# Two batch norms and the start of the attention projections: work moved between VectorE and GpSimd, signals cut finer, first groups reordered

## The chip, the core and the metric

The kernel runs as one program on one core of a Trainium2 chip. The core has five engines that each run their own instruction queue: TensorE (PE, matmuls and transposes into PSUM), VectorE (DVE), ScalarE (ACT), GpSimd (POOL) and SyncE (SP, which issues the DMAs). They meet only at semaphores: an instruction adds to a counter when it ends, and another engine's queue stops until a counter has reached a value. The metric is the device time of one execution in microseconds; lower is better.

## The reference, cut to what matters

`x` holds 128 graphs of 64 nodes with 256 features. Four layers follow each other, each as `x = layernorm(x + layer(x))`. Layer 0 is a graph convolution with windowed LSTMs, layer 3 a spectral filter. The change lies in layer 1 and the start of layer 2:

```python
# layer 1: graph convolution with two batch norms over all 8192 rows
agg = jnp.einsum('nm,bmd->bnd', A_hat, features)
h   = jax.nn.relu(_batchnorm(agg.reshape(-1, d) @ W1.T + b1, g1, be1))   # 512 channels
out = _batchnorm(h @ W2.T + b2, g2, be2)                                 # 256 channels
# layer 2: edge attention
Xq, Xv = H @ W_lin.T, H @ W_val.T
# edges (src, dst), softmax over the edges of one src node
```

A batch norm needs the mean and the variance of each channel over all 8192 rows before any row can go on, so each of the two is a point at which every group of rows has to be finished. Beside it the kernel sorts the 512 edges by source node. The rank of each edge is turned into a 0/1 permutation matrix (`perm`, 4 blocks of 128x512: a comparison of a counting row with the rank), and the source and target nodes into 0/1 matrices (`hot`, 8 blocks of 128x64); TensorE multiplies them.

## The kernel before, in words

The order of the work on every engine is written out by hand in `convolution_and_projections`, one function per engine (`on_sync`, `on_gpsimd`, `on_scalar`, `on_vector`, `on_tensor`). The 8192 rows are worked on as 16 groups of 512 (`GROUPS`, `LAST` = 15); a group has 4 tiles of 128 rows (`TILES`), 2 chunks of 128 input channels (`C`) and 4 chunks of hidden channels (`HC`). Matrix products are done as three passes of high and low parts (`product`, lines 470 to 475), so most matmuls in a trace carry line 473, 474 or 475.

**The convolution loop** (16 turns). PE mixes the nodes of a group (`ps_mix`, `mix`), transposes the rows of a group three turns ahead while there are any (`transposes`), and multiplies by W1 (`ps_hid`, signal `proj` per chunk). ACT copies the mix (line 829, `axh`), scales a later group's rows, and evicts the four hidden chunks with the bias (line 822, `hid`). DVE subtracts the copy from the mix to get the low part (line 966, `axl`), which PE needs for the product with W1; it then adds the residual rows and takes their statistics (`rows_in`), does from turn 3 on five steps of a serial recurrence of 63 (`ev.step`, lines 364 and 365, needed only in a later stage), and takes the statistics of the hidden chunks of the group before (`hidden_stats`, line 961). After the loop DVE takes the statistics of group 15 and then aggregates all four chunks (line 992).

**First batch norm.** After the mix of the last group POOL makes, in one serial chain, four `perm` blocks (line 756), each followed by two `hot` blocks (line 758), and then two sums of `hot` (lines 760 and 761), and signals `placed`. Behind them in its queue is `batch_norm` (lines 768 to 776), which waits for the aggregates. PE waits for `placed`, multiplies with `perm` (lines 1125, 1126, 1129) and signals `sorted_`. ACT waits for the batch norm and for `sorted_` before the first relu (line 855); the relu writes over the place of `perm`.

**The second product** (16 turns): relu on ACT, low parts on DVE and POOL (lines 1020 to 1026 and 783), product with W2 on PE, eviction in two halves on ACT (`drain`, line 847), statistics on DVE (`output_stats`, line 1015). `drain` signals once for both halves.

**Second batch norm and projections.** After the aggregates (line 1043) POOL does `batch_norm` again; ACT scales a group's output in two halves (`output_scaled`, line 876, one signal for both), PE transposes it (`transposes_of_output`, line 510), DVE adds the residual and takes statistics (`rows_out`), POOL turns them into scale and shift (`n2.params`, lines 2201 to 2213), ACT scales the rows (`n2.scale`, line 2218), PE transposes back (`transposes_back`, line 508), ACT and DVE split the result into high and low (`xt_hi` line 883, `xt_lo` line 1053), and PE multiplies by the query and value weights, 48 matmuls a group (`ps_q`, `ps_v`), which ACT and DVE evict (`queries`, `values`). PE's queue has, in turn g of this loop, `transposes_back(g + 1)`, `transposes_of_output(g + 3)`, and then the 48 matmuls of group g.

The whole stage ends with a barrier of all engines, and the scores of the edges begin after it.

Of the kernel before, what the change touches and what calls it, by code (L numbers as in the profile page):

```python
# [9 lines left out]
P = 128  # L10
# [454 lines left out]
def group_of(t, g):  # L465

    return t[:, g]
# [101 lines left out]
def convolution_and_projections(nc, sem, c, m, ev, before, hT, hidB, x, x1, x2, w1t, bn1, w2t, bn2, wq_t, wv_t, src_col, dst_col,  # L569
# [12 lines left out]
    with ExitStack() as ctx:  # L582
# [18 lines left out]
        with ExitStack() as tail_a:  # L601
# [23 lines left out]
            "vector_chain", "ranked", "pool_chain", "placed", "sorted", "spread", "by_node", "at", "runs", "product", "runs_copied", "adj_row", "log"))  # L625
        e_mask, ev_chain = sem("e_mask_chain"), sem("ev_pivot_chain")
        bn_chain, bn1_ready, bn2_ready = sem("bn_chain"), sem("bn1_ready"), sem("bn2_ready")
# [79 lines left out]
        def on_gpsimd(pool):  # L707
# [44 lines left out]
            pool.wait_ge(mix, GROUPS * C)  # L752
            pool.wait_ge(ranked, 1)
            s = Seq(pool, e_pool)
            for k in range(EC):
                s.after(p.tensor_scalar(perm[:, k, :], count[:, :], rank[:, k:k + 1], None, ALU.is_equal))
                for n in range(2):
                    s.after(p.tensor_scalar(hot[:, k, n, :], count[:, 0:N], col[:, n, k:k + 1], None, ALU.is_equal))
# [6 lines left out]
            def batch_norm(par, power, ready):  # L765
# [10 lines left out]
                p.tensor_tensor(par[:, :, 7], par[:, :, 2], q, ALU.subtract).then_inc(ready, 1)  # L776
            pool.wait_ge(bn, GROUPS + 1)
            batch_norm(par1, n1.power[:, :], bn1_ready)
# [35 lines left out]
        def on_scalar(act):  # L814
# [29 lines left out]
            def drain(g):  # L844
                act.wait_ge(used, (g + 1) * HC)
                for k in range(C):
                    i = a.activation(group_of(hT, g)[:, k], ps_hid[:, g % 2 * C + k], ACT.Identity, bias=par2[:, k, 0:1])
                i.then_inc(out, 1)
            act.wait_ge(bn1_ready, 1)
# [22 lines left out]
            def output_scaled(g):  # L872
                if g >= 2:
                    act.wait_ge(tr1, g - 1)
                for k in range(C):
                    i = a.activation(o_s[g % 2][:, k], group_of(hT, g)[:, k], ACT.Identity, bias=par2[:, k, 7:8], scale=par2[:, k, 6:7])
                i.then_inc(o_scaled, 1)

# [17 lines left out]
            for g in range(GROUPS):  # L896
                if g:
                    queries(g - 1)
                if g + 1 < GROUPS:
                    xt_hi(g + 1)  # L900
                if g + 2 < GROUPS:
                    n2.scale(a, act, rows(hidB, g + 2), g + 2)
                if g + 4 < GROUPS:
                    output_scaled(g + 4)
# [32 lines left out]
        def on_vector(dve):  # L937
# [20 lines left out]
            def hidden_stats(g):  # L958
# [3 lines left out]
                i.then_inc(bn, 1)  # L962
            for g in range(GROUPS):
                for ch in range(C):
                    dve.wait_ge(axh, g * C + ch + 1)
                    v.tensor_tensor(ax[1][:, ch], ps_mix[:, ch], ax[0][:, ch].bitcast(F32), ALU.subtract).then_inc(axl, 1)
# [7 lines left out]
                if g >= 3:  # L974
                    for j in range(5 * (g - 3), min(5 * (g - 2), N - 1)):
                        ev.step(v, pivots, j)
# [7 lines left out]
                if g == 2:  # L984
                    edge_rank(e, 3)
                    dve.sem_inc(ranked, 1)
                if g:
                    hidden_stats(g - 1)
            hidden_stats(LAST)
            dve.wait_ge(bn, GROUPS)  # L990
            for k in range(HC):
                i = v.bn_aggr(par1[:, k, 3:5], stats1[:, k, :, :].rearrange("p a b -> p (a b)"))
            i.then_inc(bn, 1)
# [18 lines left out]
            def output_stats(g):  # L1012
                dve.wait_ge(out, g + 1)
                for k in range(C):
                    i = v.bn_stats(stats2[:, k, g, :], group_of(hT, g)[:, k])
                i.then_inc(bno, 1)
# [44 lines left out]
            for g in range(GROUPS):  # L1061
                if g:
                    values(g - 1)
                if g + 1 < GROUPS:
                    xt_lo(g + 1)
                if g + 3 < GROUPS:
                    rows_out(g + 3)
# [20 lines left out]
        def on_tensor(pe):  # L1088
# [8 lines left out]
            for g in range(GROUPS):  # L1097
# [22 lines left out]
                if g == 0:  # L1120
                    transposes(3)

            pe.wait_ge(placed, 1)
            for k in range(EC):
# [8 lines left out]
            for g in range(GROUPS):  # L1133
                if g >= 2:
                    pe.wait_ge(out, g - 1)
                if g == 0:
# [22 lines left out]
            def transposes_of_output(g):  # L1159
                pe.wait_ge(o_scaled, g + 1)  # L1160
                if g:
                    pe.wait_ge(n2.summed, g)
                transpose_group(t, ps_tr, o_s[g % 2], c["ident"][:, :]).then_inc(tr1, 1)

# [11 lines left out]
            for g in range(GROUPS):  # L1176
                if g + 1 < GROUPS:
                    transposes_back(g + 1)
# [3 lines left out]
                if g:  # L1182
                    pe.wait_ge(qd, g)
                    pe.wait_ge(vd, g)
                else:
                    pe.wait_ge(out, GROUPS)
                for r in range(TILES):
                    f = slice(r * P, (r + 1) * P)
                    for n, dst in enumerate((ps_q, ps_v)):
# [1438 lines left out]
```

## Time and profile before

| | |
|---|---|
| median of 3 runs | 2024.41 us (2022.40 to 2024.45) |
| profiled execution | 2021.84 us, of it 2020.0 us span |
| convolution loop, first product with W1 to last | 1160.6 to 1313.6 us from the span's start |
| second product with W2 | 1326.8 to 1425.2 us |
| projections | 1452.8 to 1570 us |

The profile page gives each engine's busy time, a row of 40 slices of the span (how busy each engine was, and the clock granted to TensorE), the chain of work that ended last, and groups of instructions with the idle time ahead of them. The timeline lists single instructions: start, duration, engine, line, operation, output<-input, shape, count of merged ones, and in brackets the idle time of that engine ahead of it with what ended it. TensorE's clock has two levels, 1.2 and 2.4 GHz; a granted clock of 0.50 is the lower, 1.00 the higher. Times are microseconds from the start of the span.

### The profile page before, as it was taken

What the parts mean: (1) busy time and instruction counts of PE and PEld (TensorE: products, weight loads), DVE (VectorE), ACT (ScalarE), POOL (GpSimd) and SP (SyncE); (2) the same over time, 40 slices, a digit from 0 to 9 for tenths busy, and PEclk for the clock granted to TensorE, in tenths of its full rate; (3) what the DMA queues carried; (4) which work ended last, traced back from release to release, by engine and by line L of the source; (5) the groups of instructions that cost most, each with busy time, mean ns of one, the idle gap of its engine ahead of it and who ended that gap; (6) DMA issues with size and microseconds to landing.
All of it is one profiled execution on the core that took longest, in us unless ns stands there. A gap on an engine that the chain in (4) does not pass through costs nothing. (4 is left out here: it accounts for less than half of the span.)

```text
span 2020.0 us, 32199 instructions
## 1 busy us (share of the span) xinstructions
PE 1907.2 (94%) x11545; PEld 1612.8 (80%) x11545; DVE 1519.1 (75%) x3995; ACT 1134.7 (56%) x1755; POOL 659.6 (33%) x1676
## 2 busy tenths in 40 slices
PE   7999999999999999999999989989699899689996
PEld 7888888888899999987788778867599434479895
DVE  6888875676577677888888879868565588889575
ACT  5555555454454544444444467657575698457575
POOL 2444431332333340000000066466443000107675
PEclk9999999999999999999999999989799999899898
DMA  3111001000000000000000043112221000014022
GB/s 117 32 32 64 1 1 42 1 19 24 1 1 1 1 1 1 21 22 0 1 1 1 21 152 105 43 63 84 69 68 63 1 1 1 11 33 131 19 74 84
DMA packets 61534, 71.13 MB, mean 35 GB/s; under 512 B 3767, under 2 KB 55102, under 8 KB 61374
## 3 DMA queue, kind: packets, MB, share of 16 engines
q1 hardware_dynamic: 61374, 69.07, 10.5%
q8 instruction: 91, 1.49, 0.3%
q14 instruction: 69, 0.57, 0.1%
HBM read 43.90 MB, written 25.17 MB: 34 GB/s over the span
## 5 line engine op out<-in xcount | busy, mean ns | idle before, releaser
L2014 ACT ACTIVATE l_gates<-l_acc,l_b 128x512 f32<-128x512 f32 (+1 forms) x408 | 240.0, 620 | 91.4 <-PE l_acc L475 89.5
L473 PE MATMUL l_acc<-l_x_hi,l_w1x_hi 128*128 128x336 f32 (+1 forms) x544 | 187.2, 344 | 2.2 <-ACT l_gates L2014 2.2
L475 PE MATMUL l_acc<-l_x_lo,l_w1x_hi 128*128 128x336 f32 (+1 forms) x544 | 188.3, 346 | 0.0
L474 PE MATMUL l_acc<-l_x_hi,l_w1x_lo 128*128 128x336 f32 (+1 forms) x544 | 188.0, 346 | 0.0
L473 PE MATMUL l_acc<-l_x_hi,l_w0x_hi 128*128 128x512 f32 x464 | 181.1, 390 | 5.0 <-ACT l_gates L2014 5.0
L474 PE MATMUL l_acc<-l_x_hi,l_w0x_lo 128*128 128x512 f32 x464 | 180.6, 389 | 0.0
L475 PE MATMUL l_acc<-l_x_lo,l_w0x_hi 128*128 128x512 f32 x464 | 180.6, 389 | 0.0
L1902 ACT ACTIVATE l_x_hi<-hT 128x512 fp32r<-128x512 f32 (+1 forms) x112 | 82.6, 789 | 165.7 <-PE l_acc L475 165.7
L2021 ACT ACTIVATE l_gates<-l_cell 128x512 f32<-128x512 f32 (+1 forms) x112 | 63.7, 569 | 194.6 <-DVE l_cell L2073 158.7
L244 POOL TENSOR_TENSOR bi_shifted<-bi_shifted 32x126 f32<-32x126 f32 (+61 forms) x62 | 18.0, 290 | 421.2 <-DVE bi_shifted L231 421.2
L1247 ACT ACTIVATE leaky<-sc_g 128x1024 f32<-128x1024 f32 x128 | 121.1, 1031 | 21.8 <-PE sc_g L1361 21.4
L473 PE MATMUL l_acc<-l_h_hi,l_w0h_hi 128*128 128x512 f32 x320 | 126.1, 394 | 5.0 <-DVE l_h_lo L2085 5.0
L475 PE MATMUL l_acc<-l_h_lo,l_w0h_hi 128*128 128x512 f32 x320 | 126.0, 394 | 0.0
L474 PE MATMUL l_acc<-l_h_hi,l_w0h_lo 128*128 128x512 f32 x320 | 125.6, 392 | 0.0
L2201 POOL TENSOR_TENSOR n_tmp<-n_stats 128x4 f32<-128x4 f32 x64 | 13.3, 208 | 328.4 <-DVE n_stats L2189 327.2
L473 PEld LDWEIGHTS l_acc<-l_x_hi,l_w1x_hi 128*128 128x128 f32 x544 | 103.0, 189 | 11.0 <-ACT l_gates L2014 2.5
L2218 ACT ACTIVATE hT<-hT,n_shift,n_rstd 128x256 f32<-128x256 f32 x192 | 99.4, 590 | 21.0 <-POOL n_shift L2213 21.0
L474 PEld LDWEIGHTS l_acc<-l_x_hi,l_w1x_lo 128*128 128x128 f32 x544 | 102.9, 189 | 8.5
L475 PEld LDWEIGHTS l_acc<-l_x_lo,l_w1x_hi 128*128 128x128 f32 x544 | 102.8, 189 | 8.6
L473 PEld LDWEIGHTS l_acc<-l_x_hi,l_w0x_hi 128*128 128x128 f32 x464 | 87.1, 188 | 24.0 <-ACT l_gates L2014 6.2
L2070 DVE TENSOR_TENSOR l_gates<-l_gates 128x512 f32<-128x512 f32 (+1 forms) x72 | 43.9, 610 | 79.4 <-ACT l_gates L2014 77.8
L475 PEld LDWEIGHTS l_acc<-l_x_lo,l_w0x_hi 128*128 128x128 f32 x464 | 87.1, 188 | 18.2
(521 smaller groups left out, 6159.1 us busy)
## 6 DMA issues: line engine op xcount, KB each, us to landing
xin<-in_x_t SPq DMA_DIRECT2D x16, 512.0 KB, 3.6
hidB<-in_x SPq DMA_DIRECT2D x16, 512.0 KB, 5.0
x<-hT SPq DMA_DIRECT2D x16, 512.0 KB, 3.2
hidB<-x SPq DMA_DIRECT2D x16, 512.0 KB, 3.8
x<-hidB SPq DMA_DIRECT2D x16, 512.0 KB, 2.9
attention_residual<-x SPq DMA_DIRECT2D x16, 512.0 KB, 3.9
out_x<-hT SPq DMA_DIRECT2D x16, 512.0 KB, 2.9
l_rawx<-in_wih SPq DMA_DIRECT2D x4, 1024.0 KB, 5.4
```

The costliest lines, as they stand in the source:

```text
L244: s.after(g.tensor_tensor(prod, vb[:, lo:].unsqueeze(1).to_broadcast([self.Q, 2, w]), self.p[k % 2][:, 2:4].unsqueeze(2).to_broadcast([sel ...
L473: t.matmul(out, left[0], right[0], start=start, stop=False)
L474: t.matmul(out, left[1], right[0], start=False, stop=False)
L475: return t.matmul(out, left[0], right[1], start=False, stop=stop)
L1247: a.activation(leaky[b % RING][:, :, :], ps_g[b % GATHERS][:, :, :], ACT.Prelu, alpha=SLOPE).then_inc(leaked, 1)
L1902: i = nc.scalar.activation(as_windows(xs[s % 2][0][:, ch, 0:bg * nw], nw), cols(p, bg, nw, group, k, ch), ACT.Copy)
L2014: i = a.activation(gates[:, j, q, 0:n], acc[:, j, q, 0:n], FUNC[q], bias=b[:, o:o + 1])
L2021: a.activation(tcell[:, j, 0:n], cell[:, j, 0:n], TANH).then_inc(tc, 1)
L2070: v.tensor_tensor(i_, i_, g_, ALU.mult)
L2201: s.add(p.tensor_tensor(apart, even[:, :, 1], odd[:, :, 1], ALU.subtract))
L2218: i = a.activation(rows[:, r, :], rows[:, r, :], ACT.Identity, bias=self.shift[:, g, r:r + 1], scale=self.rstd[:, g, r:r + 1])
```

## The change

1. The `perm` comparisons go from POOL to DVE, behind the loop and ahead of the statistics of group 15; a new signal `permuted` is waited for by PE ahead of `placed`. POOL's chain keeps `hot` and the two sums.
2. On DVE the statistics of group 14 go to the head of turn 15, and those of group 15 are taken chunk by chunk, each followed by that chunk's aggregate. The recurrence takes six steps a turn, so that it ends in turn 13.
3. `drain` and `output_scaled` signal each half; `output_stats` and `transposes_of_output` wait for each half.
4. At the start of the projections PE does not transpose group 1 back ahead of the product of group 0, but in the middle of it; ACT scales group 2 before `xt_hi(1)`, and DVE does `rows_out(3)` before `xt_lo(1)`.

```diff
 on_gpsimd
             pool.wait_ge(mix, GROUPS * C)
-            pool.wait_ge(ranked, 1)
             for k in range(EC):
-                s.after(p.tensor_scalar(perm[:, k, :], count[:, :], rank[:, k:k + 1], None, ALU.is_equal))
                 for n in range(2):
                     s.after(p.tensor_scalar(hot[:, k, n, :], ...))
...
-            pool.wait_ge(bn, GROUPS + 1)
+            pool.wait_ge(bn, GROUPS + HC)
 on_scalar
             def drain(g):
-                    i = a.activation(group_of(hT, g)[:, k], ps_hid[...], ...)
-                i.then_inc(out, 1)
+                    a.activation(group_of(hT, g)[:, k], ps_hid[...], ...).then_inc(out, 1)
             def output_scaled(g):
-                    i = a.activation(o_s[g % 2][:, k], ...)
-                i.then_inc(o_scaled, 1)
+                    a.activation(o_s[g % 2][:, k], ...).then_inc(o_scaled, 1)
             for g in range(GROUPS):
                 if g:
                     queries(g - 1)
+                else:
+                    n2.scale(a, act, rows(hidB, 2), 2)
                 if g + 1 < GROUPS:
                     xt_hi(g + 1)
-                if g + 2 < GROUPS:
+                if g and g + 2 < GROUPS:
                     n2.scale(a, act, rows(hidB, g + 2), g + 2)
 on_vector
             for g in range(GROUPS):
+                if g == LAST:
+                    hidden_stats(g - 1)
...
-                    for j in range(5 * (g - 3), min(5 * (g - 2), N - 1)):
+                    for j in range(6 * (g - 3), min(6 * (g - 2), N - 1)):
                         ev.step(v, pivots, j)
...
-                if g:
+                if 0 < g < LAST:
                     hidden_stats(g - 1)
-            hidden_stats(LAST)
-            dve.wait_ge(bn, GROUPS)
+            dve.wait_ge(mix, GROUPS * C)
+            for k in range(EC):
+                v.tensor_scalar(perm[:, k, :], count[:, :], rank[:, k:k + 1], None, ALU.is_equal).then_inc(permuted, 1)
             for k in range(HC):
+                dve.wait_ge(hid, LAST * HC + k + 1)
+                v.bn_stats(stats1[:, k, LAST, :], hidden_chunk(LAST, k)).then_inc(bn, 1)
+                dve.wait_ge(bn, LAST + k + 1)
                 i = v.bn_aggr(par1[:, k, 3:5], ...)
...
             def output_stats(g):
-                dve.wait_ge(out, g + 1)
                 for k in range(C):
+                    dve.wait_ge(out, g * C + k + 1)
...
                 if g:
                     values(g - 1)
+                else:
+                    rows_out(3)
                 if g + 1 < GROUPS:
                     xt_lo(g + 1)
-                if g + 3 < GROUPS:
+                if g and g + 3 < GROUPS:
                     rows_out(g + 3)
 on_tensor
+            pe.wait_ge(permuted, EC)
             pe.wait_ge(placed, 1)
...
             def transposes_of_output(g):
-                pe.wait_ge(o_scaled, g + 1)
...
-                transpose_group(t, ps_tr, o_s[g % 2], ...).then_inc(tr1, 1)
+                for k in range(C):
+                    pe.wait_ge(o_scaled, g * C + k + 1)
+                    for r in range(TILES):
+                        i = t.transpose(ps_tr[:, r, k * P:(k + 1) * P], o_s[g % 2][:, k, r * P:(r + 1) * P], ...)
+                i.then_inc(tr1, 1)
...
             for g in range(GROUPS):
-                if g + 1 < GROUPS:
+                if g and g + 1 < GROUPS:
                     transposes_back(g + 1)
                 if g + 3 < GROUPS:
                     transposes_of_output(g + 3)
...
                 for r in range(TILES):
+                    if g == 0 and r == TILES // 2:
+                        transposes_back(1)
```

## Rows read from the trace of the kernel before

**Rows 1.** The page, busy time of each engine, share of the span, instructions.
```profile
PE 1907.2 (94%) x11545; PEld 1612.8 (80%) x11545; DVE 1519.1 (75%) x3995; ACT 1134.7 (56%) x1755; POOL 659.6 (33%) x1676
```

**Rows 2.** Timeline of the convolution loop: DVE in turns 12 and 13.
```profile
1280.02 0.69 DVE L966 TENSOR_TENSOR ax<-c_mix,ax 128x512 fp32r<-128x512 f32 x1 [0.46 <-ACT ax L829]
...
1283.20 0.14 DVE L364 RECIPROCAL ev_inverse<-ev_pivot 128x1 f32<-128x1 f32 x1
...
1285.72 1.29 DVE L961 BATCH_NORM_STATS2 bn_stats<-hT 128x6 f32<-128x512 f32 x2
...
1288.11 0.68 DVE L966 TENSOR_TENSOR ax<-c_mix,ax 128x512 fp32r<-128x512 f32 x1
```

**Rows 3.** Timeline of the loop: PE at the product of turn 4.
```profile
1206.27 0.47 PE L473 MATMUL c_hid<-ax,wa_hi 128*128 128x512 f32 x1 [0.96 <-DVE ax L966]
```

**Rows 4.** Stretches: length, PE, PEld, DVE, ACT, POOL busy (instructions), granted clock, DMA, GB/s.
```profile
1319.60:1321.00 1.40, 1.37 (x3) 1.16 (x4) 0.00 (x0) 0.00 (x0) 1.25 (x2) 0.50 0.00 0
1383.60:1385.20 1.60, 0.08 (x2) 0.08 (x1) 1.57 (x3) 1.53 (x3) 0.00 (x0) 1.00 0.15 27
```

**Rows 5.** Timeline around the first batch norm, all engines.
```profile
1307.15 1.58 POOL L756 TENSOR_SCALAR e_perm<-e_count,e_rank 128x512 fp32r<-128x512 f32 x1 [11.97 <-PE c_mix L475]
...
1307.70 0.69 DVE L966 TENSOR_TENSOR ax<-c_mix,ax 128x512 fp32r<-128x512 f32 x1 [0.65 <-ACT ax L829]
...
1308.82 0.98 POOL L758 TENSOR_SCALAR e_hot<-e_count,e_col 128x64 fp32r<-128x64 f32 x2
...
1309.46 0.69 ACT L822 ACTIVATE hT<-c_hid,par 128x512 f32<-128x512 f32 x1 [1.79 <-PE c_hid L475]
...
1314.39 0.69 DVE L961 BATCH_NORM_STATS2 bn_stats<-hidB 128x6 f32<-128x512 f32 x1 [0.32 <-ACT hidB L822]
...
1315.12 1.93 DVE L992 BATCH_NORM_AGGREGATE par<-bn_stats 128x2 f32<-128x96 f32 x4
...
1319.63 0.79 PE L1125 MATMUL c_tr<-e_perm,e_both 128*128 128x512 f32 x1 [5.99 <-POOL e_both L761]
...
1322.81 0.21 POOL L776 TENSOR_TENSOR par<-par 128x4 f32<-128x4 f32 x1
...
1325.09 0.81 ACT L855 ACTIVATE f_hi<-hT,par 128x512 fp32r<-128x512 f32 x1 [10.72 <-PE c_mix L1129]
...
1326.84 0.76 PE L473 MATMUL c_hid<-f_hi,w_hi 128*128 128x512 f32 x1 [1.85 <-DVE f_lo L1023]
```

**Rows 6.** Timeline in the second product: one-input DVE operations beside and after POOL's.
```profile
1379.09 2.67 POOL L783 TENSOR_TENSOR f_lo<-f_full,f_hi 128x512 fp32r<-128x512 f32 x2 [0.36 <-DVE f_hi L1026]
...
1381.27 0.77 DVE L1009 TENSOR_SCALAR e_keep_start<-e_drop_start 128x512 f32<-128x512 f32 x1
...
1382.08 0.43 DVE L1010 TENSOR_SCALAR e_drop_start<-e_drop_start 128x512 f32<-128x512 f32 x1
```

**Rows 7.** Timeline around the second batch norm, all engines.
```profile
1425.18 1.27 ACT L847 ACTIVATE hT<-c_hid,par 128x512 f32<-128x512 f32 x2 [3.65 <-PE c_hid L475]
...
1426.48 1.29 DVE L1015 BATCH_NORM_STATS2 bn_stats<-hT 128x6 f32<-128x512 f32 x2 [3.63 <-ACT hT L847]
...
1431.91 2.93 ACT L876 ACTIVATE oS<-hT,par 128x512 f32<-128x512 f32 x4 [5.47 <-POOL par L776]
...
1433.57 1.94 PE L510 MATMUL c_tr<-ident,oS 128*128 128x128 f32 x8 [8.43 <-ACT oS L876]
```

**Rows 8.** Timeline at the start of the projections, all engines.
```profile
1447.57 1.23 DVE L1053 TENSOR_TENSOR x2t<-c_mix,x2t 128x1024 fp32r<-128x1024 f32 x1 [2.66 <-ACT x2t L883]
...
1449.55 1.97 PE L508 MATMUL c_mix<-ident,hidB 128*128 128x128 f32 x8 [3.07 <-ACT hidB L2218]
...
1450.36 0.20 POOL L2213 TENSOR_TENSOR n_shift<-n_tmp,n_rstd 128x4 f32<-128x4 f32 x1
...
1452.76 0.36 PE L473 MATMUL c_hid<-wa_hi,x2t 128*128 128x256 f32 x1
...
1458.60 1.04 PE L508 MATMUL c_mix<-ident,hidB 128*128 128x128 f32 x8
```

More of the change, by code:

```diff
@@ L625, in convolution_and_projections @@
             "vector_chain", "ranked", "pool_chain", "placed", "sorted", "spread", "by_node", "at", "runs", "product", "runs_copied", "adj_row", "log"))
-        e_mask, ev_chain = sem("e_mask_chain"), sem("ev_pivot_chain")
+        e_mask, ev_chain, permuted = sem("e_mask_chain"), sem("ev_pivot_chain"), sem("e_permuted")
         bn_chain, bn1_ready, bn2_ready = sem("bn_chain"), sem("bn1_ready"), sem("bn2_ready")
@@ L846, in drain @@
                 for k in range(C):
-                    i = a.activation(group_of(hT, g)[:, k], ps_hid[:, g % 2 * C + k], ACT.Identity, bias=par2[:, k, 0:1])
-                i.then_inc(out, 1)
+                    a.activation(group_of(hT, g)[:, k], ps_hid[:, g % 2 * C + k], ACT.Identity, bias=par2[:, k, 0:1]).then_inc(out, 1)
             act.wait_ge(bn1_ready, 1)
@@ L875, in output_scaled @@
                 for k in range(C):
-                    i = a.activation(o_s[g % 2][:, k], group_of(hT, g)[:, k], ACT.Identity, bias=par2[:, k, 7:8], scale=par2[:, k, 6:7])
-                i.then_inc(o_scaled, 1)
+                    a.activation(o_s[g % 2][:, k], group_of(hT, g)[:, k], ACT.Identity, bias=par2[:, k, 7:8],
+                                 scale=par2[:, k, 6:7]).then_inc(o_scaled, 1)
             def xt_hi(g):
@@ L1134, in on_tensor @@
                 if g >= 2:
-                    pe.wait_ge(out, g - 1)
+                    pe.wait_ge(out, (g - 1) * C)
                 if g == 0:
@@ L1159, in transposes_of_output @@
             def transposes_of_output(g):
-                pe.wait_ge(o_scaled, g + 1)
                 if g:
                     pe.wait_ge(n2.summed, g)
-                transpose_group(t, ps_tr, o_s[g % 2], c["ident"][:, :]).then_inc(tr1, 1)
+                for k in range(C):
+                    pe.wait_ge(o_scaled, g * C + k + 1)
+                    for r in range(TILES):
+                        i = t.transpose(ps_tr[:, r, k * P:(k + 1) * P], o_s[g % 2][:, k, r * P:(r + 1) * P], c["ident"][:, :])
+                i.then_inc(tr1, 1)
             def transposes_back(g):
@@ L1185, in on_tensor @@
                 else:
-                    pe.wait_ge(out, GROUPS)
+                    pe.wait_ge(out, GROUPS * C)
                 for r in range(TILES):
+                    if g == 0 and r == TILES // 2:
+                        transposes_back(1)
                     f = slice(r * P, (r + 1) * P)
```

## The prediction

> **What bounds the kernel now.** I read four views in this order. The page first: TensorE is busy for 94% of the span [rows 1], so a change pays only where it takes away one of the few stretches in which TensorE stands still or runs at the lower clock. Then the list of waits, which is where these stretches are found: one stop of 5.99 us before the products with `perm`, one of 1.85 us before the second product [rows 5], one of 8.43 us before the first transposes of the output [rows 7] and one of 3.07 us before the second transposes back [rows 8]. Then the timeline of each such place, all engines side by side, to see which queue ends last there. Last the granted clock of the stretches: after the stop of 5.99 us TensorE came back at 0.50, after a stop of 1.5 us it went on at 1.00 [rows 4]. All four stops lie between stages that wait for each other, and the barrier behind the stage passes a shift on in full, so what is won there should reach the end.
>
> **The loop: a loss (A).** From turn 3 on DVE does six steps instead of five. Five steps take 1285.72 - 1283.20 = 2.52 us, so one more is 0.50. In turn 12 DVE has one idle stretch, 0.46 us before the second subtraction, and the first subtraction of turn 13 follows without any [rows 2]: DVE has 0.46 us to give and is asked for 0.50. PE waits for the first subtraction, which comes 0.5 later, but it has the transposes of another group to do meanwhile. In turn 4 that cover is already gone: PE waits 0.96 us for DVE [rows 3], and the added step is paid there in full, 0.5. For the other turns with six steps I add 0.2 in all. Turns 14 and 15 lose five and three steps, but there DVE waits for ACT, so nothing is won. The most it can cost is each of ten steps in full, 5.0; the least is 0.5. I take 0.7, since the cover in rows 2 is nearly enough.
>
> **First batch norm: a gain (B).** Before, POOL's chain of `perm` and `hot` ends at 1319.6, when PE starts. `batch_norm` is behind it in POOL's queue and runs to 1322.81 + 0.21 = 1323.0, so it takes 3.4. PE's products go from 1319.63 to 1325.09, when ACT is released, and PE starts the second product 1.75 us later at 1326.84 [rows 5]. DVE's aggregates were done at 1315.12 + 1.93 = 1317.05; POOL's own chain was late.
>
> After, POOL loses four comparisons of 1.58 + 0.09 = 1.67 each. A pair of `hot` takes 0.98 + 0.09 = 1.07, four pairs from 1307.15 end at 1311.4; the two sums took 1319.6 - 1307.15 - 4 x 2.74 = 1.5, so POOL is through at 1312.9. DVE is free for `perm` at 1307.70 + 0.69 = 1308.4. The operation is not in the trace of before on DVE; the nearest row is the comparison-like one-input operation on 128x512, 0.43 alone and 0.77 when POOL's operation was still running (1379.09 + 2.67 = 1381.76) [rows 6]. Four take 1.7 to 3.1 us, to 1310.1 or 1311.5. POOL can lose the same 1.7 to DVE and be through at 1314.6.
>
> The Trainium skill, page "SBUF — State Buffer", section "Who interferes with whom", says that a VectorE operation in a two-port mode and a GpSimd operation hold a shared pair of ports for the whole instruction and that the later one is fully blocked. Rows 6 agree: 0.77 beside POOL and 0.43 alone. By that rule the four comparisons end near 1311.5 and B is about 5.3; without it they end at 1310.1 and B is 6.0.
>
> ACT delivers the four chunks of group 15 at 1310.15, then 1.40 apart, the last at 1314.36. Statistics take 0.69 and an aggregate 1.93 / 4 = 0.48, with the waits 1.2 a chunk. If DVE is free early, the last chunk decides: 1314.39 + 1.2 = 1315.6. If `perm` ends at 1311.5, the four chunks queue up: 1311.5 + 4 x 1.2 = 1316.3. POOL's `batch_norm` then ends at 1319.0 to 1319.7. PE ends the loop's last product at 1319.63 - 5.99 = 1313.64 and can start with `perm` between then and 1314.7; at 0.50 these products took 5.46, at 1.00 they can't take less than half, so they end between 1316.4 and 1320.2. The new wait for `permuted` (1311.5 at the latest) ends ahead of the old one for `placed` and holds nothing. ACT's first relu starts at the later of the two, 1319.0 to 1320.2 instead of 1325.09. I take 1319.7: B = 5.4, bounds 4.9 to 6.1. PE then stops for about 3 us and will come back at 0.50, as it did before. What is late next is this chain of statistics, `batch_norm` and relu itself.
>
> **Second batch norm: two small gains (C, D).** The two evictions end at 1425.18 + 1.27 = 1426.45, the first of them some 0.6 earlier. DVE took both statistics behind the second, 1426.48 to 1427.77. With a signal for each half, only one of 0.69 is left behind the second: to 1427.17. C = 0.6, bounds 0.5 and 0.65. Then four scalings in 2.93 are 0.73 each, and PE began after two, at 1433.57. It can begin after one, at 1432.75; four transposes take 1.94 / 2 = 0.97, by which time the second half is there. D = 0.8, bounds 0.7 and 0.85 [rows 7]. In the loops these signals change nothing: PE is the busy engine there.
>
> **Order at the start of the projections: a gain (E).** The low part of group 0 is ready at 1447.57 + 1.23 = 1448.8, but PE's queue has the transposes back of group 1 ahead (released by ACT at 1449.55, after an idle 3.07) and then the transposes of group 3, so the product starts at 1452.76 and ends at 1458.60, 5.84 [rows 8]. After, PE is idle from 1446.5, does the transposes of group 3 (1.94 by rows 7) until 1448.4, and begins the product at 1448.85. The transposes back of group 1 now lie in its middle, 0.85 net of overlap at the full clock (the row at 1458.60 lasts 1.04 for eight, the one at 1449.55 1.97). End: 1448.85 + 5.84 + 0.85 = 1455.5, so E = 3.1. If the clock is still low for the first microseconds, 1.4 is lost: E = 1.6. Before 1452.76 PE came from a stop of 3.07; now the stop ahead of the product is 0.4, so I take 2.9. The moved steps: ACT's scaling of group 2 now stands ahead of `xt_hi(1)` and waits for POOL (1450.56); with its 2.07 it ends as the transposes back of group 1 do, near 1452.6, so it holds nothing unless POOL is more than 0.7 late. DVE's `rows_out(3)` fills a stretch in which DVE was idle. No DMA is moved.
>
> **Sum.** -0.7 + 5.4 + 0.6 + 0.8 + 2.9 = 9.0 us. The profiled execution took 2021.84 (2020.0 of span and 1.84 around it), so it would become 2012.8. It lies 2.6 below the median of the three runs, 2024.41; against that median the sum gives 2015.4. All lower ends together (A = 5.0) leave a gain of 2.7, all upper ends 10.1.
>
> **Rivals.** *The order doesn't pay (E = 0)*: ACT, held by POOL for group 2, delays group 1, and PE stops in the middle of the product. For it: three engines get a new order that fits within 0.7 us. Against: each of the moved steps has idle time around it in rows 8. Gain 6.1: 2018.3. *The loop pays each step in full (A = 5.0)*: for it, DVE's first subtraction has no idle time ahead; against, the 0.46 ahead of the second. Gain 4.7: 2019.7. *The change doesn't free the first batch norm*: DVE and POOL block each other so that B is about 2, and E is lost too: gain 2.7, 2021.7, within 0.2%. *Slower: the clock falls in the loop.* The added step makes PE stop in each turn; if such a stop brings the clock to 0.50 as the stop of 5.99 us did, each of ten turns would lose some 1.5 us (half of a stretch of 3 us at 0.50), 15 in all: 2024.4 - 9.0 + 15 = 2030. It decides from the first turn in which PE comes back at 0.50. Against it: the stop of 1.5 us in rows 4 was followed by 1.00; in turn 4 the stop becomes 0.96 + 0.5 = 1.46, elsewhere a few tenths.
>
> **How the numbers follow.** A difference under 0.2%, 4 us, can't be told from no change here. Forecast 0.70, the order not paying 0.12, the loop paying in full 0.08 (half of it within 0.2%), no freeing 0.06, slower 0.04. So faster 0.70 + 0.12 + 0.04 = 0.86, same 0.10, slower 0.04. Predicted 2015.4. The runs of before spread over 2 us, so I let the range go from 2011.0 (gain 11 against a run like the lowest) to 2020.0, which takes in the first two rivals.
>
> **What would show it.** B: the first `perm` on DVE near 1308 to 1309 plus A, 0.4 to 0.9 each; `batch_norm` starting before 1317 and the second product within 1.9 us of the first relu. C and D: statistics starting between the two evictions, transposes between the two scalings. E: the first projection matmul right behind `xt_lo(0)`, and eight transposes in the middle. A: the product of turn 15 begins less than 1 us later. It is wrong if PE comes back at 0.50 within the loop, if the product with `perm` ends after `batch_norm` by more than 1 us, or if PE stops in the middle of the first projection.

## The result and the profile after

The changed kernel takes 2014.0 us, median of 7 runs (2013.57 to 2018.99), beside 2024.45 for the kernel before (7 runs, 2022.4 to 2026.36): a ratio of 0.9951, 95% interval 0.994 to 0.9963, so 10.4 us faster (7.5 to 12.1). The forecast was 2015.4, a gain of 9.0. Its profiled execution took 2014.0 (span 2012.2); that of before took 2021.84.

The profile page after, to be held against [rows 1], says almost nothing: TensorE is busy for as long as before, in a span that is shorter.

```profile
PE 1906.8 (95%) x11545; PEld 1614.1 (80%) x11545; DVE 1523.9 (76%) x3999; ACT 1135.1 (56%) x1755; POOL 657.8 (33%) x1672
```

So the gain has to be read place by place. I subtract the starts of the same instruction in the two profiled executions ("turn 15" is the first product with W1 of the last turn of the loop):

| stretch (us) | before | after | gain | forecast |
|---|---|---|---|---|
| product of turn 2 to product of turn 15 | 120.60 | 121.50 | -0.90 | A -0.7 |
| turn 15 to the start of the second product | 19.64 | 13.74 | 5.90 | B 5.4 |
| second product, to its last eviction | 98.34 | 97.71 | 0.63 | none |
| last eviction to first scaling of the output | 6.73 | 6.17 | 0.56 | C 0.6 |
| first scaling to first transpose | 1.66 | 0.96 | 0.70 | D 0.8 |
| first transposes back to the last group's values | 125.60 | 122.51 | 3.09 | E 2.9 |
| from there to the end of the span | 449.89 | 452.05 | -2.16 | none |

The five forecast terms give 9.35 against 9.0. The last row, in which no line is changed, takes 2.16 back in this pair of executions. The second product is not such a row: the signals of `drain` (part 3 of the change) lie in it, and the forecast had no term for them.

**First batch norm**, timeline after, all engines, to be held against [rows 5] (columns as there):

```profile
1308.06 4.86 POOL L756 TENSOR_SCALAR e_hot<-e_count,e_col 128x64 fp32r<-128x64 f32 x8 [11.97 <-PE c_mix L475]
...
1309.22 1.77 DVE L992 TENSOR_SCALAR e_perm<-e_count,e_rank 128x512 fp32r<-128x512 f32 x4
...
1313.82 0.74 POOL L759 TENSOR_TENSOR e_both<-e_hot 128x256 fp32r<-128x256 f32 x1
...
1314.70 0.47 PE L1133 MATMUL c_tr<-e_perm,e_both 128*128 128x512 f32 x1 [0.17 <-POOL e_both L759]
...
1315.29 0.69 DVE L995 BATCH_NORM_STATS2 bn_stats<-hidB 128x6 f32<-128x512 f32 x1
...
1316.01 0.59 DVE L997 BATCH_NORM_AGGREGATE par<-bn_stats 128x2 f32<-128x96 f32 x1
...
1316.62 1.90 PE L1137 MATMUL c_mix<-e_hot,e_perm 128*128 128x128 f32 x16
1316.69 0.23 POOL L766 TENSOR_SCALAR par<-par 128x4 f32<-128x4 f32 x1 [2.14 <-DVE par L997]
...
1320.10 0.82 ACT L852 ACTIVATE f_hi<-hT,par 128x512 fp32r<-128x512 f32 x1 [4.84 <-POOL par L774]
...
1321.85 0.47 PE L473 MATMUL c_hid<-f_hi,w_hi 128*128 128x512 f32 x1 [3.34 <-DVE f_lo L1028]
```

The releaser in the brackets of ACT has changed: before, relu was released by PE's last product with `hot`, now by POOL's batch norm (L774). PE's stop ahead of the products with `perm` is down from 5.99 to 0.17, and these products end at 1318.5, 1.6 before relu starts. The path is now last eviction, statistics (L995), aggregate (L997), batch norm, relu.

The clock, stretches after (columns as in [rows 4]):

```profile
1314.70:1316.00 1.30, 1.30 (x6) 1.08 (x7) 1.20 (x2) 0.55 (x1) 0.00 (x0) 1.00 0.00 0
1321.80:1323.00 1.20, 1.15 (x4) 1.00 (x5) 0.92 (x2) 1.20 (x2) 0.84 (x1) 0.75 0.00 0
1323.00:1325.00 2.00, 2.00 (x6) 1.54 (x6) 1.78 (x3) 0.71 (x2) 1.64 (x2) 0.50 0.00 0
```

Without the long stop the products with `perm` run at 1.00, where before they began at 0.50. The second product, behind a stop of 3.34, begins at 1.00 and falls to 0.50 within its first microsecond.

**The loop**, timeline after, to be held against [rows 2, 3]:

```profile
1206.71 0.47 PE L473 MATMUL c_hid<-ax,wa_hi 128*128 128x512 f32 x1 [1.40 <-DVE ax L967]
...
1280.18 1.33 DVE L967 TENSOR_TENSOR ax<-c_mix,ax 128x512 fp32r<-128x512 f32 x2
...
1287.03 1.29 DVE L960 BATCH_NORM_STATS2 bn_stats<-hT 128x6 f32<-128x512 f32 x2
...
1289.42 1.43 DVE L967 TENSOR_TENSOR ax<-c_mix,ax 128x512 fp32r<-128x512 f32 x2
```

The 0.46 us of idle time ahead of the second subtraction is gone: the two stand in one row without a bracket. DVE has nothing left to give, and in turn 4 PE waits 1.40 instead of 0.96.

**Second batch norm and start of the projections**, timeline after, to be held against [rows 7, 8]:

```profile
1419.56 1.27 ACT L845 ACTIVATE hT<-c_hid,par 128x512 f32<-128x512 f32 x2 [3.67 <-PE c_hid L475]
...
1420.28 1.29 DVE L1020 BATCH_NORM_STATS2 bn_stats<-hT 128x6 f32<-128x512 f32 x2 [3.64 <-ACT hT L845]
...
1425.73 4.46 ACT L873 ACTIVATE oS<-hT,par 128x512 f32<-128x512 f32 x6 [4.91 <-POOL par L774]
1426.69 1.94 PE L1173 MATMUL c_tr<-ident,oS 128*128 128x128 f32 x8 [7.17 <-ACT oS L873]
...
1440.70 1.23 DVE L1058 TENSOR_TENSOR x2t<-c_mix,x2t 128x1024 fp32r<-128x1024 f32 x1 [2.80 <-ACT x2t L880]
...
1441.98 0.39 PE L473 MATMUL c_hid<-wa_hi,x2t 128*128 128x256 f32 x1 [0.67 <-DVE x2t L1058]
...
1444.93 1.03 PE L508 MATMUL c_mix<-ident,hidB 128*128 128x128 f32 x8
```

The statistics begin 0.72 behind the start of the two evictions instead of 1.30, and the transposes 0.96 behind the start of the scalings instead of 1.66. The first projection matmul starts right behind the low part of group 0, and the eight transposes back of group 1 lie inside its product without a wait ahead of them.

### The profile page after: what moved, and what is told of

Its sections match the earlier page's. It is cut to its first block and busy times, and to the rows that moved or that the text cites. A ratio compares the mean times of both kernels' runs of the same rounds, so it can differ in the third digit from the quotient of the medians.

```text
span 2012.2 us, 32197 instructions
## 1 busy us (share of the span) xinstructions
PE 1906.8 (95%) x11545; PEld 1614.1 (80%) x11545; DVE 1523.9 (76%) x3999; ACT 1135.1 (56%) x1755; POOL 657.8 (33%) x1672
```

## The experiments

Eleven runs on the chip. The whole time of a kernel spreads over 1 to 6 us from run to run, and three of the five terms are below 1 us. So each variant is judged by the same stretches of its profiled execution; its median stands beside them.

| kernel | turns 2 to 15 | turn 15 to second product | second product | first transposes back to values | values to end | median (lowest to highest) |
|---|---|---|---|---|---|---|
| before | 120.60 | 19.64 | 98.34 | 125.60 | 449.89 | 2024.45 |
| before, again | 120.47 | 19.72 | 98.35 | 125.53 | 450.24 | 2023.58 (one run) |
| after | 121.50 | 13.74 | 97.71 | 122.51 | 452.05 | 2014.0 (2013.6 to 2019.0) |
| after, again | 121.48 | 13.75 | 97.71 | 122.53 | 452.38 | 2013.03 (2011.9 to 2014.8) |
| after, third | 121.48 | 13.76 | 97.67 | 124.17 | 448.08 | 2012.88 (2010.7 to 2014.8) |
| steps spread | 120.51 | 13.75 | 98.48 | 124.26 | 447.76 | 2011.4 (2009.6 to 2013.5) |
| steps spread, again | 120.55 | 13.75 | 98.46 | 124.24 | 447.74 | 2011.71 (2011.2 to 2012.4) |
| perm on POOL | 121.44 | 21.41 | 97.67 | 122.51 | 448.53 | 2019.76 (2017.2 to 2023.6) |
| hot behind perm | 121.51 | 14.56 | 97.63 | 122.52 | 452.00 | 2015.0 (2013.9 to 2019.4) |
| aggregates last | 121.53 | 15.07 | 98.10 | 122.55 | 452.43 | 2017.96 (2014.4 to 2019.4) |
| whole signals | 121.52 | 13.74 | 99.59 | 122.52 | 447.71 | 2017.97 (2016.1 to 2020.1) |
| old order | 121.45 | 13.77 | 98.52 | 125.81 | 450.39 | 2017.05 (2014.6 to 2018.7) |
| after, shifted | 121.46 | 13.76 | 97.64 | 124.26 | 454.57 | 2018.8 (2014.4 to 2020.7) |

### The kernel before, once more

> The kernel before, unchanged, profiled once more. The stretch behind the last eviction of the projections (line 1057, group 15) to the end of the span took 449.9 us in the first profile of before and 452.1 in that of after, though no line there is changed. Theory: that stretch varies from execution to execution by the time that TensorE spends at the lower clock after each stage's start, and the first profile of before was a lucky one; this profile then shows up to that eviction what the first one did, within 0.5, and a tail of 451 to 453. Rival: the change costs the tail 2 us; then the tail is 449.9 again, within 0.5.

All stretches of the changed part came out within 0.15 us of the first profile, so the milestones of before are sound. The end of the span took 450.24, where the theory had 451 to 453 and the rival, a cost of the change, 449.9 within 0.5. So this run went the rival's way; the runs of the changed kernel below decide on it.

### B: `perm` back on POOL

```diff
+                s.after(p.tensor_scalar(perm[:, k, :], count[:, :], rank[:, k:k + 1], None, ALU.is_equal))   # POOL, as before
...
-                v.tensor_scalar(perm[:, k, :], count[:, :], rank[:, k:k + 1], None, ALU.is_equal).then_inc(permuted, 1)   # DVE
```

> The changed kernel with the four permutation blocks back on GpSimd, each ahead of its two 128x64 blocks; the statistics stay chunk by chunk. Theory: GpSimd's chain is what the first batch norm waited for, so it ends 12.4 us after it starts again and the second product begins 19.6 us after the last first product's start, instead of 13.7: 5.9 us lost, 2019.9. Rival: the aggregates chunk by chunk carry the gain and GpSimd's chain is hidden: under 2 us lost, 2016 at most.

Timeline of this variant, and below it two stretches of its clock:

```profile
1320.40 0.72 POOL L761 TENSOR_TENSOR e_both<-e_hot 128x256 fp32r<-128x256 f32 x1
...
1321.18 0.80 PE L1131 MATMUL c_tr<-e_perm,e_both 128*128 128x512 f32 x1 [6.03 <-POOL e_both L761]
...
1328.37 0.81 ACT L854 ACTIVATE f_hi<-hT,par 128x512 fp32r<-128x512 f32 x1 [12.49 <-PE c_mix L1135]
```

```profile
1321.10:1324.70 3.60, 3.52 (x8) 2.82 (x9) 0.08 (x1) 0.00 (x0) 2.74 (x10) 0.50 0.00 0
1324.70:1328.30 3.60, 3.57 (x17) 3.32 (x15) 0.73 (x1) 0.00 (x0) 0.00 (x0) 0.50 0.00 0
```

POOL's chain is late again by the old amount: PE starts 12.47 behind turn 15 (12.43 before), after a stop of 6.03 (5.99). So the whole of B hangs on this one move; the earlier statistics of group 14 and the aggregates per chunk, which this variant keeps, bring nothing while POOL is late. The stretch became 1.8 longer than in the kernel before because the products with `perm` stayed at 0.50 to their end (7.2 us) where before the clock rose to 1.00 at 1322.8 (5.46). It was expected at 19.6 and took 21.41; that the median came within 0.2 of the expected 2019.9 is chance to that extent.

### B: do DVE and POOL block each other?

```diff
             pool.wait_ge(mix, GROUPS * C)
+            pool.wait_ge(permuted, EC)
             s = Seq(pool, e_pool)
```

> The changed kernel, but POOL waits with hot until DVE has made all of perm, so that the two run one behind the other and no longer beside each other. Theory 1 (each slows the other only a little): perm still takes 1.75 us for four, hot 8 x 0.53 = 4.3 instead of 4.86, placed comes 2.3 later, PE stops some 2.5 us before the products with perm, and the second product begins 14.5 to 16.2 behind the product of turn 15, according to the clock at which these products run. Theory 2 (the engines block each other for whole instructions): perm shrinks to less than 1.6 for four, or hot to less than 4.1 for eight. In neither is the whole faster than the changed kernel: 2014.8 to 2016.5.

Groups by line of the changed kernel (line, engine, operation, count, then busy us and mean ns, idle before):

```profile
L756 POOL TENSOR_SCALAR e_hot<-e_count,e_col 128x64 fp32r<-128x64 f32 x8 | 4.2, 526 | 12.6 <-PE c_mix L475 12.0
...
L992 DVE TENSOR_SCALAR e_perm<-e_count,e_rank 128x512 fp32r<-128x512 f32 x4 | 1.8, 502 | 0.0
```

The same groups of the variant:

```profile
L757 POOL TENSOR_SCALAR e_hot<-e_count,e_col 128x64 fp32r<-128x64 f32 x8 | 3.5, 443 | 15.7 <-DVE e_perm L993 15.0
...
L993 DVE TENSOR_SCALAR e_perm<-e_count,e_rank 128x512 fp32r<-128x512 f32 x4 | 1.7, 481 | 0.0
```

One behind the other, the four `perm` take 1.67 instead of 1.77 and the eight `hot` 4.21 instead of 4.86 from first start to last end. So side by side costs DVE 0.10 and POOL 0.65, in a stretch of 1.77 us. Theory 1 holds: neither fell below the 1.6 and 4.1 of theory 2. Its price shows as well: `placed` comes later, PE stops for 2.49 and goes on at 1.00, relu waits for PE again, and the second product begins 0.8 later (14.56). There, behind a stop of only 1.85, the clock stood at 0.50 (1323.5 to 1326.5).

### B: what ends last now?

```diff
-                dve.wait_ge(bn, LAST + k + 1)
-                i = v.bn_aggr(par1[:, k, 3:5], ...)        # behind each chunk's statistics
+            dve.wait_ge(bn, LAST + HC)
+            for k in range(HC):
+                i = v.bn_aggr(par1[:, k, 3:5], ...)        # all four behind the last statistics
```

> The changed kernel, but DVE takes the four aggregates of the first batch norm in one go behind the last statistics, as the kernel before did, instead of one behind each chunk. Theory (statistics, aggregates and batch norm are the chain that ends last): four aggregates take 1.93 where one took 0.59, the batch norm starts 1.35 later, and the second product begins 15.1 behind the product of turn 15 instead of 13.74; 2015.3. Rival (the products with perm and hot are what relu waits for): they end at 1318.5, 1.6 before the batch norm, so that up to 1.6 would be theirs and nothing is seen: 13.7 and 2014.0.

Timeline of this variant:

```profile
1319.32 1.93 DVE L998 BATCH_NORM_AGGREGATE par<-bn_stats 128x2 f32<-128x96 f32 x4
...
1321.34 0.24 POOL L766 TENSOR_SCALAR par<-par 128x4 f32<-128x4 f32 x1 [3.51 <-DVE par L998]
...
1324.73 0.81 ACT L852 ACTIVATE f_hi<-hT,par 128x512 fp32r<-128x512 f32 x1 [6.18 <-POOL par L774]
```

15.07 against 15.1 expected: what is added to that chain is added to the path. The median rose by 4, of which this stretch carries 1.33; in the profiled execution the product of turn 0 alone began 1.8 later than in the changed kernel, in lines that are the same.

### A: the sixth step

```diff
-                    for j in range(6 * (g - 3), min(6 * (g - 2), N - 1)):
+                    first = 5 * (g - 3) if g < LAST - 1 else 59 if g == LAST - 1 else N - 1
+                    for j in range(first, first + 5 if g < LAST - 2 else 59 if g == LAST - 2 else N - 1):
```

> The changed kernel with the recurrence spread otherwise: five steps in turns 3 to 12 as before, nine in turn 13 and four in turn 14, where VectorE stands idle for 3.3 and 2.1 us. Theory: the product of turn 15 starts 0.9 us earlier (the loss in the loop is gone) and all the rest is as in the changed kernel: 2013.1. Rival: the sixth step isn't what delays the loop, or the nine steps delay turn 14 by as much: 2014.0.

> The variant with five steps in turns 3 to 12 and the rest in turns 13 and 14, once more, beside the changed kernel on the same chip. From its milestones it is 0.95 us faster in the loop and equal up to the values of group 15 otherwise: 2013.0 against 2014.0 if only the loop counts. Theory (the loss in the loop is the sixth step): turns 2 to 15 last 120.5 again, against 121.5. Rival (it was one lucky execution): 121.5. From the values of group 15 to the end: 447.8 again if the moment decides.

Timeline of the first of the two runs:

```profile
1207.76 0.47 PE L473 MATMUL c_hid<-ax,wa_hi 128*128 128x512 f32 x1 [0.96 <-DVE ax L967]
...
1290.69 0.69 DVE L967 TENSOR_TENSOR ax<-c_mix,ax 128x512 fp32r<-128x512 f32 x1 [0.45 <-ACT ax L827]
```

The wait of turn 4 is 0.96 again, the idle time ahead of the second subtraction is back, and the loop takes 120.51 and 120.55, as before the change. So A is the sixth step alone, 0.9 to 1.0 us, and it was avoidable: the last recurrence steps fit into turns 13 and 14. This version has the lowest median in both of its runs (2011.4, ratio 0.9938, interval 0.9925 to 0.9952; and 2011.71). That it beats the changed kernel rests on the stretch of the loop: the two kernels' whole times overlap.

### C and D: one signal for both halves

```diff
-                    a.activation(group_of(hT, g)[:, k], ...).then_inc(out, 1)
+                    i = a.activation(group_of(hT, g)[:, k], ...)
+                i.then_inc(out, C)
...
-                    a.activation(o_s[g % 2][:, k], ...).then_inc(o_scaled, 1)
+                    i = a.activation(o_s[g % 2][:, k], ...)
+                i.then_inc(o_scaled, C)
```

> The changed kernel with its part 3 undone: the eviction of the second product and the scaling of the output signal once for both halves. Theory: terms C and D are lost, so from the last eviction to the scaling 6.73 again instead of 6.17, and from the scaling to the first transpose 1.66 instead of 0.96: 1.26 later, 2015.3 against 2014.0. Rival: the finer signals only move the waiting, since the aggregates and POOL's batch norm come later by as much: 6.17 and 0.96 stay, 2014.0. The second product keeps its 97.7 to 98.5 in both.

Timeline of this variant:

```profile
1424.74 1.26 ACT L845 ACTIVATE hT<-c_hid,par 128x512 f32<-128x512 f32 x2 [3.67 <-PE c_hid L475]
...
1426.04 1.29 DVE L1022 BATCH_NORM_STATS2 bn_stats<-hT 128x6 f32<-128x512 f32 x2 [3.65 <-ACT hT L845]
...
1433.14 1.94 PE L1175 MATMUL c_tr<-ident,oS 128*128 128x128 f32 x8 [8.44 <-ACT oS L874]
```

From the last eviction to the scaling 6.74, from there to the first transpose 1.66: both terms are lost, 1.27 in all, as expected to 0.01. The expected time of 2015.3 was missed by 2.7, and the expected 97.7 to 98.5 of the second product by 1.1: it took 99.59, 1.9 more than in the changed kernel, and the first product of the loop began 1.6 later. About 1.0 of the 1.9 fell in the second product's turn 0, which lasted 8.22 instead of 7.21; in the variant with the old order, which keeps the finer signals, it lasted 8.25. The other 0.9 is the signal of `drain`. From turn 1 to the last eviction the kernel before took 91.33 in both profiles and this variant 91.37; the changed kernel took 90.49, 90.49 and 90.43, and the other variants, all with a signal for each half, 90.27 to 90.44. The waits of DVE in this stretch show why. Groups by line of the kernel before, the changed kernel and this variant, DVE during the second product:

```profile
L1015 DVE BATCH_NORM_STATS2 bn_stats<-hT 128x6 f32<-128x512 f32 x30 | 19.3, 684 | 5.4 <-ACT hT L847 5.2
...
L1020 DVE BATCH_NORM_STATS2 bn_stats<-hT 128x6 f32<-128x512 f32 x30 | 19.2, 678 | 0.4
...
L1022 DVE BATCH_NORM_STATS2 bn_stats<-hT 128x6 f32<-128x512 f32 x30 | 19.3, 683 | 5.5 <-ACT hT L845 5.3
```

With one signal DVE stands 5 us in all for the second half of an eviction before it takes the statistics of the first; with two it doesn't, and 0.8 to 0.9 of that reaches the path.

### E: the old order

The conditions of part 4 go back to what they were on PE, ACT and DVE; PE's are shown:

```diff
-                if g and g + 1 < GROUPS:
+                if g + 1 < GROUPS:
                     transposes_back(g + 1)
...
-                    if g == 0 and r == TILES // 2:
-                        transposes_back(1)
```

> The changed kernel with the order at the start of the projections as before (part 4 undone). Theory: the low part of group 0 is ready at the same time as in the changed kernel, TensorE goes through the transposes back of group 1 and those of group 3 first, and the first projection ends 3.1 us later: 2017.1 us. Rival: most of the 3.1 us is the higher clock, which TensorE has there whatever the order, because the halves' signals already bring it to work earlier; then the loss is under 1.5 us, 2015.5 at most.

Waits of PE between 1440 and 1456 in this variant (total, times, longest):

```profile
PE c_mix L508 <- ACT hidB L2225: 5.5, 2, 3.1
```

PE stands 3.1 us ahead of the second transposes back again, and the first product begins 8.4 behind the first transposes back instead of 4.34. The stretch takes 125.81: 3.3 lost against 3.1 expected.

### What the sum did not contain: the later stages

Three runs ask why 2.16 us came back behind the last changed stretch.

> The changed kernel itself, once more. In its first profiled execution the span from the evictions of the last values group to the end, where no line is changed, lasted 452.05 us; in the kernel before and in three variants 447.8 to 450.4. Theory (the clock's phase at the start of the later stages differs from execution to execution): this one lasts between 447.5 and 451.0, the time is about 2012 to 2014, and the start of the second product still lies 13.7 to 13.8 behind the product of turn 15. Rival (the change costs the later stages 2 us, for instance by what it leaves in a buffer or a queue): 452 again, and 2014.

> The changed kernel a third time. Its two profiled executions both came back at 0.50 at the start of the spectral filter, and their part from the values of group 15 to the end lasted 452.05 and 452.38 us; three variants kept 1.00 there and took 447.7 to 448.5. Theory (what the clock does there hangs on the moment at which the stage begins, which this kernel hits alike each time): 452.0 to 452.5 a third time. Rival (it differs by chance from one execution to the next): 447.5 to 450.5 is as likely.

```diff
             values(LAST)
+            for k in range(6):
+                v.bn_aggr(par1[:, k % HC, 8:10] if k >= HC else par1[:, k, 3:5], ...)   # needed by nothing
```

> The changed kernel with six aggregates that nothing needs behind the values of group 15 on DVE (0.48 each, 2.9 us), so that every later stage begins 2.9 later than in the changed kernel, about where the variant with the steps spread out had it. Theory (the moment decides): the later stages then go as in that variant, 447.8 us instead of 452.2, and the added 2.9 us cost nothing or even less: the part from the values of group 15 to the end lasts 450.7 with the delay in it, 2012.5 in all. Rival (by chance, or by something that the change leaves behind): 452.2 + 2.9 = 455.1, and 2016.9.

The first of these went the rival's way (452.38). The second went against the theory that had been formed from that: the same kernel took 448.08 in its third profile, although its next stage, the scores of the edges, began only 0.2 us later in the span than in the second (1566.53 and 1566.33). The third had 454.57, as its rival said, but it didn't reach the moment it was made for: its loop began 1.1 later and its projections came back at 0.50, so the scores began at 1571.66, not at the 1568.86 of the variant with the steps spread out. So a cost of the change does not stand, since 448.08 is below the 449.89 of before; nor does the moment in the span at which the stage begins, as the only cause. What differs is in the clock. Stretches of the changed kernel's first profile, at the start of the projections and at the first products with the attention's output weights (the place that the expectations call the start of the spectral filter):

```profile
1441.90:1444.50 2.60, 2.52 (x21) 2.52 (x22) 2.57 (x6) 1.47 (x4) 1.43 (x6) 1.00 0.35 120
...
1798.00:1802.00 4.00, 4.00 (x32) 3.88 (x29) 1.23 (x1) 1.02 (x1) 0.00 (x0) 0.50 0.02 4
```

The same two places in its third profile:

```profile
1440.90:1443.50 2.60, 2.51 (x11) 2.51 (x12) 2.57 (x6) 1.46 (x4) 1.44 (x6) 0.50 0.35 122
...
1798.00:1802.00 4.00, 4.00 (x83) 3.80 (x87) 1.79 (x2) 1.03 (x1) 0.00 (x0) 1.00 0.01 4
```

It is one program, and the clock is the other way round at both places. TensorE's idle time ahead of them doesn't explain it: 0.67 in both profiles at the first, and at the second the shorter stop, 3.13, came back at 0.50 and the longer, 3.40, at 1.00. At the projections 0.50 costs 124.17 - 122.51 = 1.66 us. From the second place to the first product of the spectral filter it took 65.8 us with the clock at 0.50 at first, 63.4 at 1.00; with 0.9 lost in the first products of the spectral filter (8.17 against 7.28, there from a longer time at 0.50) that makes 3.3 of the 4.0 by which the two ends differ. The Trainium skill, page "TensorE: Matmul & The Clock Gate", section "What's actually happening", says that the gate's window runs free, does not begin anew with a kernel, and so lets one kernel change its clock at other points from run to run. These two profiles agree. What decides between the two levels in a given execution wasn't settled.

## Why the prediction came out, step by step

**Which stops pay.** The stops of PE that the list of waits gave [rows 5, 7, 8] were the right places: 5.99 became 0.17, 8.43 became 7.17, and the 3.07 is gone; only the 1.85 ahead of the second product grew, to 3.34, since PE now arrives there early. What was won, 9.96 us by the last group's values, was passed on in full up to that point.

**A, mis-sized.** 0.9 instead of 0.7. Turn 4 cost 0.43, close to the 0.5. The 0.2 for the other turns was too little: five of them lengthened by 0.11 to 0.32, 0.84 together, and a later turn, from which the prediction expected nothing, gave 0.40 back. "Nearly enough" cover in [rows 2] meant a small loss in many turns, not none.

**B, mechanism right, size near the upper bound.** 5.9 against 5.4, in bounds 4.9 to 6.1. The term that was off is the four comparisons on DVE. They took 0.44 each, not 0.77 when beside POOL, and ended at 1311.0, which is 1310.1 of the other branch moved by A's 0.9. So DVE was free when the first chunk came, and the last chunk decided. The price fell on POOL, which was through at 1314.56, or 1313.65 without A's 0.9, in the middle of the 1312.9 to 1314.6; PE needed it at 1314.5, so it cost 0.17 of idle time and nothing on the path. By the Trainium skill's rule (page "SBUF — State Buffer", section "Who interferes with whom") one of the two would have been fully blocked during each instruction of the other, if the comparison runs in a two-port mode; the 0.77 of [rows 6] pointed that way. Four comparisons of DVE and the three of POOL beside them took 2.1 us together, where one behind the other they would take 1.67 + 1.6: here the measurement decides, and it shows a delay by parts. What the neighbour in [rows 6] was, POOL's operation with two inputs of 128x512, is another case than a 128x64 comparison with one input; I took the row with the same DVE operation and overlooked that the other half of the pair differed.

**The clock behind the stop.** That PE "will come back at 0.50, as it did before" was wrong for the first half microsecond only: two matmuls at 1.00, then 0.50 to about 1325.7, 3.3 us against some 2.8 before. For the products with `perm` both speeds were kept open; they ran at 1.00 and took 3.8. The prediction's price for the slow case was misread, though: the 5.46 of before were at 0.50 only until 1322.8. Wholly at 0.50 they took 7.2 in the variant with `perm` on POOL, which would have put their end at 1321.9 and the lower bound of B at 3.2 instead of 4.9.

**C and D.** 0.56 and 0.70 against 0.6 and 0.8. For D the transposes were put 0.84 behind the start of the first scaling and came 0.96 behind it. The step that failed is "in the loops these signals change nothing: PE is the busy engine there". It holds in the projections (122.51 with the finer signals, 122.52 without), but in the second product the signal of `drain` gained 0.8, more than C or D brought.

**E.** 3.09 against 2.9, and 3.3 in the reverse experiment. The two ends of the range, 3.1 at the full clock and 1.6 with the clock still low, are what the profiles then showed: 122.5 in most, and 124.2 (E = 1.4) in four. Taking 2.9 between them was an average of two cases of which each execution shows one. None of the moved steps held anything up: ACT finished the scaling of group 2 at 1445.85, as the transposes back ended at 1445.96.

**Not in the sum.** The second product gained 0.63: 0.84 from the signals, less 0.20 in its turn 0. The later stages lost 2.16 without any change to their lines. So that 9.0 came so near to the measured gain is in part luck: the five terms gave 9.35, and the median holds gains and losses that have no term. All upper ends together are 10.2, not 10.1. Against the profile's own time the sum said 2012.8 and the profile of after took 2014.0. The median fell by 10.4, so the median forecast of 2015.4 was 1.4 too high while the profile's was 1.2 too low; both are of the size of what one profile differs from another of the same kernel (448.08 to 452.38 in the last stretch alone).

**The rivals.** The order paid, so E = 0 falls. The loop paid 0.9, not 5. The two engines did not block each other enough to matter. The clock did not fall in the turns with six steps: PE's longest wait there is the 1.40 of turn 4, and the granted clock stayed at 1.00 from there to the loop's end. The argument that had been given against this rival, a stop of 1.5 followed by 1.00, was thin: the row of the second product in [rows 5], 0.76 long behind a stop of 1.85, stood at 0.50.

## What to carry to other kernels

When an engine's serial chain is what the next stage waits for, give the part of it that another idle engine can do to that engine, and then look at which chain ends next: here it was statistics and batch norm, and what it gained or lost counted in full. Work that is spread over a loop should be put where the loop has idle time that a row shows, not in equal shares: the sixth step took the last 0.46 us of cover and cost 0.9, and moving it to two turns at the end cost nothing. A finer signal can pay inside a loop in which TensorE is the busiest engine too, if an engine that feeds it stands waiting for the second half. For gains of one to three microseconds in two thousand, compare the starts of the same instruction in two profiles, stretch by stretch; whole times of one kernel differed by more than that.

## What the runs showed that was not expected

- The same program had TensorE at 0.50 or 1.00 at the start of a stage, with idle time ahead of it that was the same (0.67) or longer where the clock was higher (3.40 against 3.13); 1.66 us hang on it at the projections and 2.4 at the attention's output product.
- A stop of 6.0 us ahead of the products with `perm` was followed by 3.2 us at 0.50 in one profile and by 7.2 us, to the end of the products, in another; a stop of 2.49 by none, although the next stop of that same profile, 1.85 ahead of the second product, was followed by 0.50.
- DVE's comparison of 128x512 beside POOL's of 128x64 lost 0.10 in four, POOL's lost 0.65 in eight, though both ran at the same time for 1.77 us.
- A signal for each half of an eviction shortened the second product by 0.8 to 0.9 us behind its first turn, in a loop in which TensorE stands still for more than 0.1 us only once (1.4 to 1.5 us).
